# Four edits to a six-stage transformer kernel: expert choice on GpSimd, tokens as the stationary operand, causal selections on GpSimd, and half of the denominators without a logarithm

**Trace summary.** One profiled execution on the slowest core, in us unless ns is written; L12 is line 12 of the kernel. 1 busy time (PEld: TensorE's weight loads), 2 busy tenths in 40 slices (PEclk: granted clock), 3 DMA queues, 4 the chain that ended last, 5 costly groups with the idle time before them and its releaser, 6 DMA issues.

```text
span 197.2 us, 4164 instructions; the slowest of 8 cores (194.9 to 197.2 us)
## 1 busy us (share of the span) xinstructions
PE 186.1 (94%) x1610; PEld 158.4 (80%) x1610; DVE 106.0 (54%) x399; ACT 91.9 (47%) x210; POOL 35.4 (18%) x78
## 2 busy tenths in 40 slices
PE   7799999999999999998999999999999999999991
PEld 5599997887787787787899987898775677788881
DVE  3496857547526536537565566950258903689000
ACT  3454453756856856854322234324363473524320
POOL 7078512012012022024000001330010000213100
PEclk9999999999999999999999999999999999999998
DMA  5999999910000000000000000000000000000001
GB/s 99 245 286 333 322 345 313 346 71 3 0 0 2 3 0 0 3 0 0 0 3 0 2 3 2 0 3 0 3 0 0 3 0 3 0 2 3 0 0 30
DMA packets 4454, 11.98 MB, mean 61 GB/s; under 512 B 593, under 2 KB 2257, under 8 KB 4177
## 3 DMA queue, kind: packets, MB, share of 16 engines
q1 hardware_dynamic: 4434, 11.71, 19.4%
HBM read 11.58 MB, written 0.13 MB: 59 GB/s over the span
## 4 chain that ended last, share of the span: by engine, by line
PE 70%; DVE 13%; ACT 8%; DMA 3%; issue 3%; POOL 1%; SPq 1%; DVEq 0%
PE ps L392 8%; PE ps L590 8%; PE ps L602 4%; PE ps L344 4%; PE ps L513 4%; PE ps L379 3%; PE ps L381 3%; PE ps L380 3%; PE ps L520 3%; DMA w<-w_in 3%; PE ps L619 2%; PE ps L671 2%; ACT L856 2%; PE ps L657 2%; PE ps L665 2%
## 5 line engine op out<-in xcount | busy, mean ns | idle before, releaser
L1315 POOL TENSOR_TENSOR rstd<-mv,mhalf 128x1 f32<-128x1 f32 x28 | 15.4, 558 | 118.3 <-DVE mv L982 67.4
L344 PE MATMUL ps<-ident_b 128*128 128x256 bf16 x238 | 32.3, 277 | 0.0
L344 PEld LDWEIGHTS ps<-ident_b 128*128 128x128 bf16 x238 | 23.1, 101 | 4.8 <-issue 1.1
L379 PE MATMUL ps<-z_high,w_high 128*128 128x256 f32 x64 | 19.5, 304 | 1.3 <-DVE w_low L1084 1.3
L825 ACT ACTIVATE wide<-ps 128x512 f32<-128x512 f32 x18 | 10.7, 595 | 21.0 <-PE ps L381 20.3
L392 PE MATMUL ps<-w,wide 128*128 128x128 f32 x144 | 19.2, 277 | 0.3 <-DVE wide L1035 0.3
L1035 DVE TENSOR_TENSOR wide<-wide,ps 128x512 f32<-128x512 f32 x18 | 12.3, 685 | 11.4 <-ACT wide L825 10.2
L392 PEld LDWEIGHTS ps<-w,wide 128*128 128x128 f32 x144 | 17.6, 192 | 0.7 <-DVE wide L1035 0.5
L381 PE MATMUL ps<-z_high,w_low 128*128 128x256 f32 x64 | 18.1, 283 | 0.0
L380 PE MATMUL ps<-z_low,w_high 128*128 128x256 f32 x64 | 18.1, 282 | 0.0
L590 PE MATMUL ps<-xin,w 128*128 128x64 f32 x128 | 15.9, 277 | 0.3
(11 more groups left out here) (199 smaller groups left out, 365.8 us busy)
## 6 DMA issues: line engine op xcount, KB each, us to landing
w<-w_in SPq DMA_DIRECT2D x2, 2048.0 KB, 22.9
wb<-wb_in SPq DMA_DIRECT2D x4, 768.0 KB, 11.4
w<-w_in SPq DMA_DIRECT2D x9, 256.0 KB, 6.9
w<-w_in SPq DMA_DIRECT2D x9, 128.0 KB, 6.7
wa<-wa_in SPq DMA_DIRECT2D x1, 256.0 KB, 12.6
rope<-rope_in SPq DMA_DIRECT2D x1, 256.0 KB, 14.4
x<-x_in SPq DMA_DIRECT2D x1, 128.0 KB, 2.2
x_out<-x SPq DMA_DIRECT2D x1, 128.0 KB, 3.1
```

Source lines behind the costliest of these rows:

```text
L344: pe.matmul(ps[:, bank, 0:SPARE_WIDTH].rearrange("p (n c) -> p n c", c=P), ident_b[:], ident_b[:, None, :].broadcast_to([P, SPARE_WIDTH // ...
L379: pe.matmul(o, w_high[:, e - 1, w], z_high[:], start=True, stop=False)
L1315: pool.tensor_tensor(rstd[:, t:t + 1], mv[:, t, 1:2], mhalf[:, t:t + 1], ALU.pow).then_inc(root_ready, 1)
```

**Starting point.**

| what | before |
|---|---|
| median of 3 runs | 199.47 us (198.82 to 200.17) |
| profiled execution's own time, and its span on the slowest core | 198.94 us, 197.2 us |
| spans of the 8 cores | 194.9 to 197.2 us |
| PE busy | 186.1 us, 94% |
| DVE busy | 106.0 us, 54% |
| ACT busy | 91.9 us, 47% |
| POOL busy | 35.4 us, 18% |
| granted PE clock on the 8 cores | 0.996 to 1.0 |

**Computes.**

```python
def ffn_top2(x, router_w, experts_bias, w1, w3, w2, sw1, sw3, sw2):      # _L0_ffn_ref; D, H, E, K = 128, 256, 8, 2
    shared_out = (silu(x @ sw1) * (x @ sw3)) @ sw2
    logits = x @ router_w.T + experts_bias
    rw, sel = jax.lax.top_k(logits, 2)
    rw = softmax(rw)
    cw = (one_hot(sel, 8) * rw[..., None]).sum(axis=1)
    eo = silu(einsum('td,edh->teh', x, w1)) * einsum('td,edh->teh', x, w3)
    return einsum('te,teh,ehd->td', cw, eo, w2) + shared_out

def linear_attention(x, ...):                                            # _L0_attn_ref
    for i in range(4):
        residual = x
        q, k, v = x @ Wq[i] + bq[i], x @ Wk[i] + bk[i], x @ Wv[i] + bv[i]
        Q, K = elu(q) + 1.0, elu(k) + 1.0
        KV = einsum('nsh,nsh->nh', K, v)
        Ksum = sum(K, axis=1)
        Z = 1.0 / (Q * Ksum[:, None, :] + 1e-06)
        V = Q * KV[:, None, :] * Z
        a = gelu(gelu(V @ Wo[i] + bo[i]))
        x = ln(a + residual, ln1_s[i], ln1_b[i])
        residual = x
        f = gelu(gelu(x @ W1[i] + b1[i]) @ W2[i] + b2[i])
        x = ln(f + residual, ln2_s[i], ln2_b[i])
    return x

def causal_attention(x, W_attn, b_attn, W_proj, b_proj):                 # _L1_attn_ref; 16 heads of 8
    q, k, v = split(x @ W_attn + b_attn, 3)
    q, k = rope(heads(q)), rope(heads(k))
    att = einsum('bhqd,bhkd->bhqk', q, k) / sqrt(8)
    att = softmax(where(causal, att, -inf), axis=-1)
    return merge(einsum('bhqk,bhkd->bhqd', att, v)) @ W_proj + b_proj

def ffn_capacity(x, gate_w, w1, w2):                                     # _L1_ffn_ref; 8 experts, FF 512, k = 64 tokens each
    probs = softmax(einsum('ntd,ed->nte', x, gate_w))
    g, m = jax.lax.top_k(probs.transpose(0, 2, 1), 64)
    xin = x[batch_idx, m]
    h = gelu(einsum('nekd,edf->nekf', xin, w1), approximate=False)
    h = einsum('nekf,efd->nekd', h, w2)
    return zeros.at[batch_idx, m].add(g[..., None] * h)

# x is (8, 256, 128); norm is a layer norm without scale
x = x + 0.5 * ffn_top2(norm(x))
x = x + linear_attention(norm(x))
x = x + 0.5 * ffn_top2(norm(x))
x = x + 0.5 * ffn_capacity(norm(x))
x = x + causal_attention(norm(x))
x = x + 0.5 * ffn_capacity(norm(x))
```

**Change tried.** Causal attention computes the turned scores without masks; POOL writes zeros above the diagonal into the exponentials of the two diagonal tiles afterwards. The product for the values moves ahead of the first scores, and the spare products before the second scores go from 2 to 12. In linear attention the second half of the tokens takes the denominator from POOL and a reciprocal from DVE; ACT keeps the first half. In the capacity stage the first three pairs of an expert stage take the tokens as the stationary operand and 512 weight columns as the moving one, and the hidden tile is then turned by four transposes and copied by ACT; the last pair is computed as before, and the copies of y1 go from ACT to DVE. In the top-2 stage most of the choice goes from DVE to POOL. The diff, without declarations of semaphores and tiles:

```diff
-         "attn0_inverse": 5, "attn0_norm1_0": 17, "attn0_norm1_1": 18, "attn0_norm1_2": 18, "attn0_norm1_3": 21, "attn0_norm2": 4, "ffn1_norm": 4, "ffn1_rows": 2, "ffn1_columns": 1, "ffn1_softmax": 14, "ffn1_rank": 3,
+         "attn0_inverse": 5, "attn0_values": 8, "attn0_norm1_0": 2, "attn0_norm1_1": 6, "attn0_norm1_2": 6, "attn0_norm1_3": 10, "attn0_norm2": 4, "ffn1_norm": 4, "ffn1_rows": 2, "ffn1_columns": 1, "ffn1_softmax": 14, "ffn1_rank": 3,
...
-        h1 = wide[:].rearrange("p n c -> p (n c)").rearrange("p (e f k) -> p e f k", e=EXP, f=F1T)
+        hT = wide[:].rearrange("p n (f k) -> p n f k", f=F1T)
+        h1 = wide[:, PAIRS - 1, :].rearrange("p (e f k) -> p e f k", e=2, f=F1T)
+        htok = hid[:].rearrange("p f t -> p (f t)").rearrange("p (n c) -> p n c", n=2)
...
-        A1_V, A1_OUT, A1_FLIP, A1_TURN, A1_PROJ = 4, ((4, 4, 4, 4), (5, 5, 6, 6)), (7, 2), (3, 0), (1, 4)
+        A1_V, A1_OUT, A1_FLIP, A1_TURN, A1_PROJ = 4, ((0, 0, 0, 0), (1, 1, 2, 2)), (3, 4), (5, 6), (0, 1)
...
+                        if t == 0:
+                            spare(A0_SPARE, "attn0_values")
...
-                        pe.wait_ge(h_done, C + c - 1)
+                        pe.wait_ge(gelu_done, C + c - 1)
                     if call == 0 and c == 0:
                         pe.wait_ge(w1_loaded, 16)
+                    pe.wait_ge(xin_done, G + c + 2)
                     for k in range(2):
-                        if k == 0 or c == 0:
-                            pe.wait_ge(xin_done, G + k + 1 if c == 0 else G + c + 2)
+                        if c < PAIRS - 1:
+                            ins = pe.matmul(ps[k * CAP:(k + 1) * CAP, UP[c % 2], 0:F1], xin[:, c, k * CAP:(k + 1) * CAP], w1[:, 2 * c + k, :],
+                                            start=True, stop=True)
+                            continue
                         for f in range(F1T):
                             ins = pe.matmul(ps[:, UP[c % 2], (k * F1T + f) * CAP:(k * F1T + f + 1) * CAP],
                                             w1[:, 2 * c + k, f * P:(f + 1) * P], xin[:, c, k * CAP:(k + 1) * CAP], start=True, stop=True)
                     ins.then_inc(h_ready, 1)
+                def hidden_turned(c):
+                    pe.wait_ge(gelu_done, C + c + 1)
+                    if c >= 1:
+                        pe.wait_ge(hT_done, TURNS * call + c)
+                    for f in range(F1T):
+                        ins = pe.transpose(ps[:, TURNED, half(f)], htok[:, c % 2, half(f)], ident[:])
+                    ins.then_inc(hT_ready, 1)
                 def down(c):
-                    pe.wait_ge(h_done, C + c + 1)
+                    if c < PAIRS - 1:
+                        pe.wait_ge(hT_done, TURNS * call + c + 1)
+                    else:
+                        pe.wait_ge(gelu_done, C + c + 1)
                     if c >= 1:
                         pe.wait_ge(y_done, C + c)
                     if call == 0 and c == 0:
                         pe.wait_ge(w2_loaded, 16)
                     for f in range(F1T):
                         for k in range(2):
-                            ins = pe.matmul(ps[k * CAP:(k + 1) * CAP, DOWN, 0:P], h1[:, 2 * c + k, f, :], w2[:, 2 * c + k, f * P:(f + 1) * P],
+                            hidden = hT[:, c, f, k * CAP:(k + 1) * CAP] if c < PAIRS - 1 else h1[:, k, f, :]
+                            ins = pe.matmul(ps[k * CAP:(k + 1) * CAP, DOWN, 0:P], hidden, w2[:, 2 * c + k, f * P:(f + 1) * P],
...
-                for c in range(PAIRS):
-                    up(c)
-                    if c + 1 < PAIRS:
-                        gather(c + 1)
-                    gates_turned(c)
-                    if c >= 1:
-                        down(c - 1)
-                for c in range(PAIRS - 2):
-                    scatter(c)
-                down(PAIRS - 1)
-                for c in range(PAIRS - 2, PAIRS):
-                    ins = scatter(c)
-                ins.then_inc(scat_ready, 1)
+                up(0)
+                gates_turned(0)
+                gather(1)
+                hidden_turned(0)
+                up(1)
+                gates_turned(1)
+                gather(2)
+                down(0)
+                hidden_turned(1)
+                up(2)
+                gather(3)
+                gates_turned(2)
+                down(1)
+                hidden_turned(2)
+                up(3)
+                gates_turned(3)
+                scatter(0)
+                down(2)
+                scatter(1)
+                down(3)
+                scatter(2)
+                scatter(3).then_inc(scat_ready, 1)
...
-                                            start=(kt == 0 and (hg == 0 or banks[hg] != banks[hg - 1])), stop=(kt == t), skip_group_check=True)
+                                            start=(kt == t and (hg == 0 or banks[hg] != banks[hg - 1])), stop=(kt == 0), skip_group_check=True)
...
+                for t in HALVES:
+                    ins = pe.matmul(ps[:, A1_V, half(t)], z[:, half(t)], wa[:, 2 * P:3 * P], start=False, stop=True, skip_group_check=True)
+                ins.then_inc(v_ready, 1)
                 pe.wait_ge(stk_done, 2 * HG)
                 products(0, ALL, q, k, 0, 0, P, every).then_inc(s_ready, 1)
-                for t in HALVES:
-                    ins = pe.matmul(ps[:, A1_V, half(t)], z[:, half(t)], wa[:, 2 * P:3 * P], start=False, stop=True, skip_group_check=True)
-                ins.then_inc(v_ready, 1)
                 masked((5, 6, 7), cmask, SEQ, 2, P)
                 pe.wait_ge(vaug_done, 1)
                 masked((4,), cmask, SEQ, 2, P)
-                spare_zeros(2)
+                spare_zeros(12)
                 products(4, ALL, q, k, P, 0, SEQ, (0, 1)).then_inc(s_ready, 1)
-                pe.wait_ge(max_done, 1)
-                masked((0, 1), cmaskT, P, HG, 0)
                 pe.wait_ge(max_done, 2)
-                masked((2, 3), cmaskT, P, HG, 0)
-                products(0, ALL, k, q, 0, 0, P, every)
+                products(0, ALL, k, q, 0, 0, P, every, fresh=True)
                 lower(0, 0, LOW)
                 pe.wait_ge(max_done, 3)
                 masked((4, 5), cmask, SEQ, 2, P)
                 products(4, HIGH, q, k, P, 0, SEQ, (2, 3)).then_inc(s_ready, 1)
                 pe.wait_ge(max_done, 5)
-                products(4, LOW, k, q, 0, P, P, every, fresh=True)
+                pe.wait_ge(p_done, 1)
+                products(0, LOW, k, q, P, P, P, every, fresh=True)
+                lower(1, 0, LOW)
+                pe.wait_ge(max_done, 6)
+                pe.wait_ge(p_done, 2)
+                products(0, HIGH, k, q, P, P, P, every, fresh=True)
+                lower(1, 0, HIGH)
+                products(4, ALL, k, q, 0, P, P, every, fresh=True)
                 lower(1, 4, LOW)
-                pe.wait_ge(p_done, 2)
-                masked((2, 3), cmaskT, P, HG, 0)
-                pe.wait_ge(max_done, 6)
-                products(4, HIGH, k, q, 0, P, P, every, fresh=True)
                 lower(1, 4, HIGH)
-                products(0, HIGH, k, q, P, P, P, every)
-                lower(1, 0, HIGH)
                 pe.wait_ge(p_done, 3)
+                pe.wait_ge(kept, 2)
                 outputs(0, 0, every, A1_OUT[0]).then_inc(o_ready, 1)
-                masked((0, 1), cmaskT, P, HG, 0)
-                products(0, LOW, k, q, P, P, P, every)
-                lower(1, 0, LOW)
                 pe.wait_ge(p_done, 4)
-                outputs(1, 0, every, A1_OUT[1])
-                pe.wait_ge(ot_done, 1)
+                pe.wait_ge(kept, 4)
+                outputs(1, 1, every, A1_OUT[1])
+                pe.wait_ge(p_done, 6)
+                outputs(1, 0, (0, 1), A1_OUT[1]).then_inc(o_ready, 1)
+                outputs(1, 0, (2, 3), A1_OUT[1]).then_inc(o_ready, 1)
+                pe.wait_ge(ot_first, 1)
                 flip(0, every).then_inc(flip_ready, 1)
-                pe.wait_ge(p_done, 6)
-                outputs(1, 1, (0, 1), A1_OUT[1]).then_inc(o_ready, 1)
-                outputs(1, 1, (2, 3), A1_OUT[1]).then_inc(o_ready, 1)
-                turn(0)
                 project_bias(0)
-                pe.wait_ge(ot_done, 2)
+                pe.wait_ge(ot_left, 1)
                 flip(1, (0, 1))
                 pe.wait_ge(ot_right, 1)
                 flip(1, (2, 3)).then_inc(flip_ready, 1)
+                turn(0)
...
-                    if e == 0:
+                    if call == 0 and 1 <= e < EXPERTS0 - 2:
+                        high_weights(e + 2)
+                    if e == 1:
                         act.wait_ge(e21_in, call + 1)
                         act.activation(e21[:], e21[:], ACT.Tanh, scale=0.5).then_inc(e21_ready, 1)
-                    if call == 0 and 1 <= e < EXPERTS0 - 2:
-                        high_weights(e + 2)
...
-                    logs = []
-                    for t in HALVES:
-                        act.wait_ge(qq_done, HT * b + t + 1)
```

(158 more changed lines are left out.)

**Forecast.** No one engine was taken to bound the kernel: PE bounds the experts, a chain of ACT, DVE, PE and POOL linear attention. Terms of 2.3, 0.7, 0.7 and 0.2 us sum to 3.9 us: 195.6 us, between 193.8 and 197.4.

**Outcome.** Faster: a run takes 2.6% less time than it did.

The changed kernel takes 194.38 us (median of 4 runs, 194.29 to 194.71), the one before 199.14 us (4 runs, 198.78 to 200.17): a ratio of 0.974, 95% interval 0.971 to 0.978. That is 4.8 us less; 195.6 was forecast, in a range from 193.8 to 197.4.

The account below looks back on a forecast made before the run.

Parts of the forecast that it names:

- Linear attention: Four blocks: ACT sheds one logarithm and one exponential; blocks 0 to 2 gain 0.63 us each, block 3 about 0.4: 2.3 us.
- The shift: Linear attention: with one logarithm and one exponential gone from ACT, the table load starts about 0.65 us sooner.
- the second half does come late: Linear attention: the second half's reciprocal, estimated at 1 us, would be there before the second gelu wants it.
- The spare products of block 3: Linear attention, block 3: PE's own 21 spare products end the wait, only part go, so the gain is about 0.4 us.
- Causal attention: Values' product delays the maxima by 0.6 us; PE sheds two mask groups and flips less between outputs: net gain 0.7 us.
- the 4.62 us of the first four: Causal attention: the maxima run on DVE for 4.62 us, almost without a gap, from the first scores on.
- one group of 1.05: Causal attention: of two mask groups of about 1.05 us shed by PE, one lies in the tail after the last maximum.
- Capacity experts: Two calls, three pairs each: two 512-column products take 0.9 to 1.35 us, transposes add 0.44; gain 0.7 us for both calls.
- Top-2 experts: First call: PE's 0.45 us wait goes, low weights queue behind the choice on POOL: 0.2 us gained; second call nothing.
- the forecast's way to a slower kernel: POOL's eight small operations at 0.6 us each: low weights stall PE 2 us, second halves late, zeros hold outputs: 201.5 us.

**Why the prediction was right, and which of its terms were wrong.**

**The main cause.** The kernel went from 199.14 to 194.38 us because two latency chains became shorter: linear attention from 61.69 to 59.79 us and causal attention from 27.31 to 25.58. With only linear attention put back a full-clock core needs 61.71 us for it again, with only causal attention put back 27.31 for that, and the rest of the kernel keeps its lengths but for a quarter of a microsecond in the second call of the top-2 experts. The capacity stages add 0.93 us. The forecast, 195.6 us within 193.8 to 197.4, was right in direction and size. Part of that is luck: 3.9 us less were forecast and 4.8 came, and the sum hides terms that were off both ways, causal attention by 1.0 us, linear attention by 0.4 the other way, and the clock, which was left out.

**Linear attention: 2.3 us were forecast, 1.9 came.** The reasoning, that the table load moves up by what ACT sheds and the gelu waits for the load, held. The shift was taken as 0.65 us; it is 0.53, from sum of keys to gelu 2.43 us after against 2.96 before: with two halves the exponentials started 0.09 us before the logarithms ended, and with one half the exponential has to wait for its logarithm. And the second half does come late, which the forecast denied: its reciprocal takes 0.95 us (1 us was estimated), the second half's gelu waits 0.23 us for the product behind it, and a block takes 14.47 us instead of 14.96, so that a little less than 0.5 of the 0.53 us is left, and 1.90 us in the four blocks. The spare products of block 3, which were to hold it back, didn't.
**Causal attention: 0.7 us were forecast, 1.73 came.** This is the term that was mis-sized most. The values' product does delay the first scores, by 0.72 us (0.6 forecast), but the six maxima, which took 7.29 us with a gap (the forecast named the 4.62 us of the first four), then run in 6.91 without one, and the last ends 0.34 us later only. Behind it, up to the end of the outputs, the tail shrank from 8.08 to 5.63 us, by 2.45. The masks in it, two pairs of products of 0.59 and 0.60 us, are about what the forecast took off (one group of 1.05). What it counted too low is the order. Two of the three half blocks of turned scores in the tail now run together, 16 products in 0.67 us where 8 took 0.66, and the first turn of the outputs (0.66 us) moved behind them, where 0.38 us came back. With the masks alone put back, as products, the stage is 1.2 us longer, and with all of causal attention put back 1.7, both on cores at 0.81 of the clock, as most cores of those chips were: the masks are the larger part, the order the smaller. How the order's part divides between its moves is read from the rows and was not tested. The outputs on PE run without a gap behind POOL's selections (1.1 us for two banks), so these didn't hold it.

**Capacity experts: 0.7 us were forecast for both calls, 0.43 + 0.50 = 0.93 came.** The two products of 512 columns take 1.01 to 1.08 us, in the range that was given (0.9 to 1.35), and with that edit alone put back the second call takes 23.17 us again instead of 22.67.

**Top-2 experts: 0.2 us were forecast, 0.95 less 0.25 came.** The median core gained 0.95 us in the first call and every core lost 0.25 in the second. The low weights did not stall PE behind the choice, whose seven operations (the forecast counted eight) take 0.19 to 0.31 us each on POOL; the forecast's way to a slower kernel, 0.6 us each, was far off. What the forecast overlooked is that DVE's choice was stretched while POOL made low weights: in the kernel before a cast of 4 elements took 1.50 us where it otherwise takes 0.17. Core 2 there, DVE and then POOL, and last the same cast on core 0, beside no low weight:

```profile
9.70 1.50 DVE L1050 CAST ixf<-ix 128x4 f32<-128x4 uint32 x1
...
11.28 1.27 DVE L1056 TENSOR_TENSOR oh<-iota_e,ixf 128x16 f32<-128x16 f32 x2
```

```profile
9.47 1.28 POOL L1325 TENSOR_TENSOR w_low<-w,w_high 128x512 fp32r<-128x512 f32 x1 [4.55 <-ACT w_high L809]
...
11.14 1.31 POOL L1325 TENSOR_TENSOR w_low<-w,w_high 128x512 fp32r<-128x512 f32 x1
```

```profile
10.84 0.17 DVE L1050 CAST ixf<-ix 128x4 f32<-128x4 uint32 x1
```

The Trainium skill, "SBUF — State Buffer", on who interferes with whom, has the rule: an instruction of VectorE with two inputs in SBUF, or in a two-port mode, is locked out by one of GpSimd that reads SBUF and started first, until that one ends. The comparisons, with two inputs in SBUF, agree: they started 0.14 us behind the second low weight and ended 0.10 us behind its end. The cast is stretched too, but it ended 0.03 to 0.46 us behind the first low weight in the five cores of the kernel before that show it, and the later ends are not explained. A core that meets this takes 23.3 to 23.7 us from DVE's own low weight to linear attention, another 22.0 to 22.6. Five of eight cores met it in the kernel before, and one of six at full clock with the choice alone put back on DVE; of the 20 full-clock cores profiled with the choice on POOL none took over 22.6. So the edit's gain is some 1.2 us on those cores and hardly anything on the others; what decides how many meet it stays open. The quarter of a microsecond in the second call is also open: in the kernel after DVE's addition of the second half starts 0.43 us behind the statistics of the first, with the choice or with linear attention put back 0.21, and no row names what released it.

**What the forecast left out: the clock.** Block 0 keeps 2 of its 17 spare products behind the values, and PE idles 0.56 us there. In 11 of the 32 cores of the four executions of the kernel after the mean clock is 0.991. Here is such a core in windows of one microsecond each (columns: stretch, length, busy time of PE, PEld, DVE, ACT and POOL, granted clock, DMA share and GB/s), first core 0, which fell, then core 1:

```profile
40.00:41.00 1.00, 1.00 (x7) 1.00 (x7) 0.94 (x4) 0.33 (x2) 0.00 (x0) 0.54 0.57 213
41.00:42.00 1.00, 1.00 (x7) 1.00 (x6) 0.23 (x2) 0.77 (x4) 0.00 (x0) 0.50 0.16 66
```

```profile
40.00:41.00 1.00, 1.00 (x11) 1.00 (x11) 0.96 (x5) 0.76 (x3) 0.00 (x0) 1.00 0.43 180
```

The clock goes to its lower level, 1.2 GHz, for 3.4 us, from 40.09 us on, 1.3 us behind the end of that wait, and the core is 1.64 us later from there on (61.43 against 59.79). Over all executions of kernels with the 2 products, the one after and those with another part of it put back, 17 of 58 full-clock cores fell; with six more products there, or with linear attention put back, none of 24, and none of 12 of the kernel before. So on a core at full clock a fall hangs on that gap; why only some cores fall stays open, and cores at 0.81 fell too with the gap filled (three of four in the traced execution). Its price in the kernel's time, about 1.4 us from the slowest fallen core of an execution (192.6 to 192.9 us) to the slowest other (191.1 to 191.5), is worked out and not measured: with the gap filled the slowest core was one at 0.81, and the time the same as without (212.77 us against 212.76).

**What to carry to other kernels.**

Size each edit by the stage it is in and by what ends last there: shortening a chain pays by the shift of its last link, and work that is taken off an engine pays in full only behind the last wait of the stage. When an engine's share of a split goes to a slower path, compare the arrival of both halves at the next common step. When a wait gets shorter, recount the spare work per wait and look at the clock of every core and not of one: here 11 of 32 fell, and the slowest sets the time.

**What the hardware showed that was not expected.**

Small operations on DVE took up to 1.50 us instead of 0.17 while POOL made its low weights (128x512 subtractions of 1.3 us). Behind 0.56 us without a product some cores fell to half clock for 3.4 us and others stayed at full clock, under one program. Most cores of two chips kept a clock of 0.81 to about 174 us of the span, and then had 1.00 with PE nearly as busy (99% from 150 to 170 us, 95% from 176 to 196, in core 1 of the kernel after): the kernel before then took 217 to 218 us, and single cores in the same executions, also beside held ones on the same die, spanned 195 to 198.
